# Second node pass of a two-layer graph network: x1 in eight copies, psU copied by ScalarE, the last normalisation on GpSimd

## The chip, the cores and the metric

One core of a Trainium2 chip runs one program. Its engines are TensorE (PE; PEld is its weight load), VectorE (DVE), ScalarE (ACT), GpSimd (POOL) and SyncE (SP), each with its own queue of instructions, and they wait for each other by semaphores. The metric is the device time of one execution in microseconds; lower is better.

## The reference

A residual and normalised SAGE layer is followed by a residual and normalised layer with edge features, over 50000 nodes of 256 features and 12500 edges sorted by target. The part that the change touches is the last: everything after `aggr`.

```python
# layer 1: h = relu(mean_in(x) @ W1l.T + b1 + x @ W1r.T); z = mean_in(h) @ W2l.T + b2 + h @ W2r.T
x = _layernorm(x + z)                       # x1 in the kernel
# layer 2
e = relu(raw @ W_e1.T + b_e1) @ W_e2.T + b_e2
edge_emb = (e * (polarity + 0.01)) @ W_le.T + b_le
msg = relu(x[src] + edge_emb)
aggr = segment_sum(msg, dst, num_segments=N)
h = (x + aggr) @ W_g1.T + b_g1
hn = (h - mean(h)) * rsqrt(var(h) + 1e-5) * ln_g + ln_b
out = _layernorm(x + relu(hn) @ W_g2.T + b_g2)
```

## The kernel before, in words

The program runs six stages one after the other, with a barrier between them. setup loads and splits weights. edge0 and edge1 go over 49 batches of 256 edges for the first layer. dense1 goes over the nodes and writes x1. edge2 goes over the edges for the second layer. dense2 goes over the nodes again and writes the output. A node stage has 98 groups of 512 nodes, four tiles of 128 (J). An fp32 product is made of three matmuls in the faster fp32r format, with a high and a low part of each operand (product): hi*hi, hi*lo, lo*hi.

dense2 for group k does this, with its stage names:

- SyncE: load reads the slots (which row of agg_tab each node has) and x1[k]; load_again, four steps later, reads the same x1 rows a second time, into x1b, for the residual. Its wait is for the sum of an older group.
- GpSimd: gather issues four indirect DMAs, one for each tile, that bring the aggregates into ag. root("u") and root("o") compute 1/sqrt(var + eps) by a power, and minus the mean times it (shift), for the inner and for the last normalisation.
- TensorE: turn_y transposes x1 and ag into psY, where they add up. u_rows(0), u_rows(1) multiply by W_g1 into psU. turn_hn transposes the normalised rows hn into psN. o_rows(0), o_rows(1) multiply by W_g2 into psO, with b_g2 added by one more matmul for each tile.
- ScalarE: y_hi copies psY to the high part, norm("u") makes hn, h_hi applies gain, bias and relu while it copies psN twice, norm("o") makes the output rows o, and store issues their DMA.
- VectorE: y_lo and h_lo make the low parts, total("u") adds b_g1 to psU, total("o") adds x1b to psO, stats and variance give mean and variance.

The order on each engine is written out by hand: pipelined(eng, n, stages) takes (stage, lag) pairs, and in step i runs each stage for group i - lag in the order of the list. It emits a peeled head, a hardware loop over two groups, and a peeled tail. A buffer has two copies (two), taken in turn; psY, psU, psN and psO have one each and fill PSUM. upto and landed compute the semaphore value of group k, with back or a shift for an older one.

The lists of dense2 before are these (lag behind the name):

```python
sp:   [(load, 0), (load_again, 4)]
pool: [(root("u"), 3), (root("o"), 7), (gather, 0)]
pe:   [(o_rows(1), 6), (turn_hn, 4), (u_rows(0), 1), (o_rows(0), 5), (u_rows(1), 1), (turn_y, 0)]
act:  [(store, 7), (h_hi_, 4), (norm("u", us, hn), 2), (y_hi_, 0), (norm("o", os_, o), 6)]
```

In the profile's names x_tab is x1_tab, f_x is f_x1, and digits of buffers are left out.

## Time and profile before

| | us |
|---|---|
| median of 3 runs | 3848.29 (3824.62 to 3851.39) |
| profiled execution | 3843.57, its span 3841.8 |

The page's slices (40 of 96 us) show the stages: dense1 in slices 9 to 24, edge2 in 25 to 27, dense2 from 28 on.

```profile
PE   3666688979999999999999997886888888888887
DVE  5666477755555555555555554664777777777777
ACT  0000233323333333333333333443666666666666
POOL 4665455524445444454545453444555555555554
PEclk7888899989999999999999998998999999899988
DMA  5877444445555555455554553554666666566554
```

A digit is the busy share of the slice in tenths, and PEclk the clock that TensorE was granted in tenths of full speed. "issue" as a releaser means that the engine waited for nothing that the profile shows. Times of the rows below are microseconds from the span's start.

### The profile page before, as it was taken

To read this page: it belongs to the slowest core of one execution; us is meant where nothing else is said; L and a number is where in the kernel's file an instruction comes from. 1 tells how busy PE (TensorE), PEld (TensorE's weight loads), DVE (VectorE), ACT (ScalarE), POOL (GpSimd) and SP (SyncE) were. 2 spreads that over 40 slices of the span, in tenths; PEclk is the share of its full clock that TensorE was granted. 3 is DMA by queue.
4 is the path that set the end of the run, shared out by engine and by line. 5 is a ranking of instruction groups with operands and counts; after the bars stand their busy time and mean duration, and the time that the engine had idled before them with its cause. 6 is when DMAs were issued, how large, how long until landed. Compare 5 with 4: busy or idle time off the path is not lost. (4 is left out here: it accounts for less than half of the span.)

```text
span 3841.8 us, 73339 instructions
## 1 busy us (share of the span) xinstructions
PE 3171.4 (83%) x22259; PEld 2924.3 (76%) x22259; DVE 2407.7 (63%) x5479; ACT 1564.9 (41%) x2598; POOL 1958.6 (51%) x1972
## 2 busy tenths in 40 slices
PE   3666688979999999999999997886888888888887
PEld 2454688878888888888888887776788777877877
DVE  5666477755555555555555554664777777777777
ACT  0000233323333333333333333443666666666666
POOL 4665455524445444454545453444555555555554
PEclk7888899989999999999999998998999999899988
DMA  5877444445555555455554553554666666566554
GB/s 152 247 247 247 134 144 147 148 133 165 165 169 175 166 168 165 167 164 169 170 179 165 164 170 123 158 161 135 171 173 175 176 175 178 170 174 177 173 168 150
DMA packets 307608, 648.73 MB, mean 169 GB/s; under 512 B 90730, under 2 KB 168944, under 8 KB 307568
## 3 DMA queue, kind: packets, MB, share of 16 engines
q0 software_dynamic: 73696, 257.08, 25.0%
q1 hardware_dynamic: 139008, 198.44, 16.4%
q10 hardware_dynamic: 94864, 192.70, 13.7%
q8 instruction: 21, 0.34, 0.0%
q14 instruction: 19, 0.16, 0.0%
HBM read 454.88 MB, written 193.18 MB: 169 GB/s over the span
## 5 line engine op out<-in xcount | busy, mean ns | idle before, releaser
L840 ACT ACTIVATE d_hT_hi<-d_psH 128x512 fp32r<-128x512 f32 x392 | 234.6, 599 | 883.2 <-PE d_psH L140 883.2
L777 POOL TENSOR_TENSOR d_xb<-d_pq,d_x 128x1024 f32<-128x1024 f32 x98 | 233.0, 2378 | 578.7 <-DMA d_pq<-pq_tab,d_slot 377.6
L1152 POOL DMA_INDIRECT f_ag<-agg_tab,f_slot x392 | 400.2, 1021 | 217.7 <-DMA f_slot<-slot_tab 108.4
L769 POOL DMA_INDIRECT d_pq<-pq_tab,d_slot x392 | 398.5, 1017 | 201.4 <-issue 112.0
L869 DVE SCALAR_TENSOR_TENSOR d_hT_lo<-d_psH,d_hT_hi 128x512 fp32r<-128x512 f32 x392 | 271.0, 691 | 317.4 <-ACT d_hT_hi L840 312.6
L137 PE MATMUL d_psZ<-w2r_hi,d_hT_hi 128*128 128x256 f32 x1568 | 388.0, 280 | 0.0
L138 PE MATMUL d_psZ<-w2r_lo,d_hT_hi 128*128 128x256 f32 x1568 | 387.9, 281 | 0.0
L146 PE MATMUL d_psH<-ident,d_pq 128*128 128x128 f32 x1568 | 245.4, 280 | 133.0 <-DMA d_pq<-pq_tab,d_slot 133.0
L137 PE MATMUL d_psH<-d_xT_hi,w1r_hi 128*128 128x512 f32 x784 | 349.0, 445 | 0.0
L146 PEld LDWEIGHTS d_psH<-ident,d_pq 128*128 128x128 f32 x1568 | 189.6, 143 | 179.0 <-issue 144.0
L880 DVE TENSOR_TENSOR d_zs<-d_psZ,d_xb 128x512 f32<-128x512 f32 x196 | 135.6, 692 | 296.2 <-PE d_psZ L140 296.2
L146 PE MATMUL f_psY<-ident,f_x 128*128 128x128 f32 x784 | 147.9, 321 | 205.6 <-issue 158.7
L138 PE MATMUL d_psH<-d_xT_lo,w1r_hi 128*128 128x512 f32 x784 | 316.3, 403 | 0.0
L137 PEld LDWEIGHTS d_psZ<-w2r_hi,d_hT_hi 128*128 128x128 f32 x1568 | 295.5, 188 | 8.6
L138 PEld LDWEIGHTS d_psZ<-w2r_lo,d_hT_hi 128*128 128x128 f32 x1568 | 295.2, 188 | 8.2
L1261 DVE TENSOR_TENSOR f_yT_lo<-f_psY,f_yT_hi 128x1024 fp32r<-128x1024 f32 x98 | 119.4, 1218 | 261.2 <-ACT f_yT_hi L1219 261.0
L146 PEld LDWEIGHTS f_psY<-ident,f_x 128*128 128x128 f32 x784 | 109.6, 166 | 216.8 <-issue 216.7
L140 PE MATMUL d_psH<-d_xT_hi,w1r_lo 128*128 128x512 f32 x784 | 249.4, 400 | 0.0
L140 PE MATMUL d_psZ<-w2r_hi,d_hT_lo 128*128 128x256 f32 x1568 | 248.8, 280 | 0.0
L1219 ACT ACTIVATE f_yT_hi<-f_psY 128x1024 fp32r<-128x1024 f32 x98 | 100.6, 1026 | 333.0 <-PE f_psY L146 333.0
L137 PE MATMUL f_psU<-wg_hi,f_yT_hi 128*128 128x256 f32 x784 | 212.8, 293 | 21.3 <-issue 10.7
L137 PE MATMUL f_psO<-wg_hi,f_hT_hi 128*128 128x256 f32 x784 | 217.6, 296 | 0.0
(187 smaller groups left out, 9645.7 us busy)
## 6 DMA issues: line engine op xcount, KB each, us to landing
d_x<-in_x SPq DMA_DIRECT2D x98, 512.0 KB
x_tab<-d_x ACTq DMA_DIRECT2D x98, 512.0 KB
f_x<-x_tab SPq DMA_DIRECT2D x98, 512.0 KB
f_x1b<-x_tab SPq DMA_DIRECT2D x98, 512.0 KB
out_rows<-f_o ACTq DMA_DIRECT2D x98, 512.0 KB, 5.5
p_tab<-e_p ACTq DMA_DIRECT2D x49, 512.0 KB, 4.5
pq_tab<-e_p ACTq DMA_DIRECT2D x49, 512.0 KB, 5.9
e_line<-in_dst_line SPq DMA_DIRECT2D x144, 128.5 KB
```

Of the source, the lines that this page charges most:

```text
L137: pe.matmul(ps, left(0, k), right(0, k), start=(fresh and k == 0), stop=False, skip_group_check=skip)
L138: pe.matmul(ps, left(0, k), right(1, k), start=False, stop=False, skip_group_check=skip)
L140: final = pe.matmul(ps, left(1, k), right(0, k), start=False, stop=(k == n_k - 1), skip_group_check=skip)
L146: return pe.matmul(ps, tile, ident, start=fresh, stop=closed, is_transpose=True, skip_group_check=True)
L769: pool.indirect_dma_start(out=pq[u][:, j, :], out_offset=None, in_=pq_tab, in_offset=at(slot[u][:, j:j + 1]), bounds_check=bound, oob_is_e ...
L777: pool.tensor_tensor(xb[u][:], pq[u][:, :, HID:HID + D], x[u][:], ALU.add).then_inc(xb_ok, 1)
L840: act.activation(hT[0][u][:, m, :], psH[m % 2][:], ACT.Relu).then_inc(h_hi, 1)
L869: dve.scalar_tensor_tensor(out=hT[1][u][:, m, :], in0=psH[m % 2][:], scalar=0.0, in1=fl(hT[0][u][:, m, :]), op0=ALU.max, op1=ALU.subtract) ...
L880: dve.tensor_tensor(zs[u][:, j:j + 2, :], psZ[u][:].rearrange("p (j d) -> p j d", j=J)[:, j:j + 2, :], xb[u][:, j:j + 2, :], ALU.add).then ...
L1152: pool.indirect_dma_start(out=ag[u][:, j, :], out_offset=None, in_=agg_tab, in_offset=at(slot[u][:, j:j + 1]), bounds_check=bound, oob_is_ ...
L1219: act.activation(yT[0][u][:], psY[:].rearrange("p (c n) -> p c n", c=KD), ACT.Identity).then_inc(y_hi, 1)
L1261: dve.tensor_tensor(yT[1][u][:], psY[:].rearrange("p (c n) -> p c n", c=KD), fl(yT[0][u][:]), ALU.subtract).then_inc(y_lo, 1)
```

## The change

In dense2:

- x1 has eight copies, is loaded once (three steps behind the slot load in SyncE's list) and stays for the residual; x1b and its load go.
- slot, ag and o have four copies each.
- b_g1 is added by a matmul as b_g2 was; ScalarE copies psU into us (keep_u), in place of VectorE's total("u").
- norm("o") goes from ScalarE to GpSimd as norm_o: four tensor_scalar (subtract the mean, multiply by the root), so that root_o has no shift to make.
- the lists of all engines are rearranged.

In all stages the hardware loop turns over eight groups instead of two (TURN), with head and tail peeled accordingly. Weights that only the earlier stages use are released ahead of dense1.

```diff
+TURN = 8
...
-    head = 2 * (-(-(top + 2) // 2))
-    tail = head + (n - head) // 2 * 2
+    head = TURN * (-(-top // TURN) + 1)
+    tail = head + (n - head) // TURN * TURN
...
-    with eng.Fori(head // 2, tail // 2) as pair:
-        for i in range(2):
+    with eng.Fori(head // TURN, tail // TURN) as turn:
+        for i in range(TURN):
...
-        x1 = two("x1", ROWS)
-        slot = two("slot", [P, J], I32)
-        ag = two("ag", ROWS)
+        x1 = ring(8, "x1", ROWS)
+        slot = ring(4, "slot", [P, J], I32)
+        ag = ring(4, "ag", ROWS)
...
-        x1b = two("x1b", ROWS)
-        os_ = two("os", ROWS)
-        o = two("o", ROWS)
+        os_ = ring(2, "os", ROWS)
+        o = ring(4, "o", ROWS)
...
-            def load(k, u):
-                sp.wait_ge(ag_in[u], landed(k, 1, J))
+            def load_slot(k, u):
+                sp.wait_ge(ag_in[u], landed(k, u, 1, J, ring=4))
                 sp.dma_start(slot[u][:], rows(slot_v, k, u)).then_inc(slot_in[u], 16)
-                sp.wait_ge(y_ps, upto(k, u, 2))
+
+            def load_x1(k, u):
+                sp.wait_ge(summed["o"], upto(k, u, 8, 2))
                 sp.dma_start(flat(x1[u]), rows(x1_v, k, u)).then_inc(x1_in[u], 16)
...
-            def load_again(k, u):
-                sp.wait_ge(summed["o"], upto(k, u, 2, 2))
-                sp.dma_start(flat(x1b[u]), rows(x1_v, k, u)).then_inc(res_in[u], 16)
-
-            pipelined(sp, NG, [(load, 0), (load_again, 4)])
+            pipelined(sp, NG, [(load_x1, 3), (load_slot, 0)])
...
             def gather(k, u):
-                pool.wait_ge(slot_in[u], landed(k))
-                pool.wait_ge(y_ps, upto(k, u, 2))
+                pool.wait_ge(slot_in[u], landed(k, u, ring=4))
+                pool.wait_ge(y_ps, upto(k, u, 4))
...
+            def norm_o(k, u):
+                _, mv, _, rs, _ = LN["o"]
+                pool.wait_ge(rooted["o"], upto(k, u))
+                pool.wait_ge(o_out[u], landed(k, u, 1, ring=4))
+                pool.sem_inc(waited, 1)
+                for j in range(J):
+                    final = pool.tensor_scalar(o[u][:, j, :], os_[u][:, j, :], mv[u][:, j, 0:1], rs[u][:, j:j + 1],
+                                               ALU.subtract, ALU.mult)
+                final.then_inc(normed["o"], 1)
...
-            pipelined(pool, NG, [(root("u"), 3), (root("o"), 7), (gather, 0)])
+            pipelined(pool, NG, [(gather, 0), (root_o, 7), (norm_o, 7), (root_u, 3)])
...
-                            if n == "o":
-                                pe.matmul(bank[:, j * D:(j + 1) * D], bias2[0][:], bias2[1][:], start=True, stop=False)
+                            pe.matmul(bank[:, j * D:(j + 1) * D], ones2[:], bias2[n][:], start=True, stop=False)
...
-            pipelined(pe, NG, [(o_rows(1), 6), (turn_hn, 4), (u_rows(0), 1), (o_rows(0), 5),
-                               (u_rows(1), 1), (turn_y, 0)])
+            pipelined(pe, NG, [(o_rows(1), 6), (turn_y, 0), (turn_hn, 4), (o_rows(0), 5), (u_rows(0), 1),
+                              (u_rows(1), 1)])
...
+            def keep_u(half):
+                def stage(k, u):
+                    j = 2 * half
+                    act.wait_ge(row_ps["u"], upto(k, u, 0, 2, half + 1))
+                    act.wait_ge(normed["u"], upto(k, u, 2))
+                    act.activation(us[u][:, j:j + 2, :], psU[:].rearrange("p (j d) -> p j d", j=J)[:, j:j + 2, :],
+                                   ACT.Identity).then_inc(summed["u"], 1)
                 return stage
...
-            pipelined(act, NG, [(store, 7), (h_hi_, 4), (norm("u", us, hn), 2), (y_hi_, 0), (norm("o", os_, o), 6)])
-            all_landed(act, o_out, NG)
+            pipelined(act, NG, [(store, 8), (h_hi_, 5), (keep_u(0), 2), (keep_u(1), 2), (norm_u, 3), (y_hi_, 0)])
+            all_landed(act, o_out, NG, ring=4)
...
-            pipelined(dve, NG, [(stats("u", us, 1), 2), (y_lo_, 1), (total("o", psO, os_, 1), 6), (variance("u"), 2),
-                                (stats("o", os_, 1), 6), (total("u", psU, us, 0), 1), (stats("u", us, 0), 1),
-                                (total("o", psO, os_, 0), 5), (variance("o"), 6), (total("u", psU, us, 1), 1), (h_lo_, 4),
-                                (stats("o", os_, 0), 5)])
+            pipelined(dve, NG, [(stats("o", os_, 1), 6), (variance("o"), 6), (stats("u", us, 1), 2),
+                               (variance("u"), 2), (total_o(0), 5), (y_lo_, 0), (stats("o", os_, 0), 5),
+                               (stats("u", us, 0), 1), (h_lo_, 4), (total_o(1), 5)])
```

What stands in GpSimd's queue inside the loop of dense2, before: the gathers of one group (line 1152), then both roots, each with its shift, then the gathers of the next. ISA and REGISTER_ALU rows set registers for the waits.

```order
L1152 DMA f_ag0<-agg_tab,f_slot0 128x256 x4
L1160 ISA
L1161 REGISTER_ALU
L1162 TENSOR_TENSOR f_u_rs0<-f_u_ve0,minus_half 128x4
L1164 TENSOR_TENSOR f_u_shift0<-f_u_shift0,f_u_rs0 128x4
L1160 ISA
L1161 REGISTER_ALU
L1162 TENSOR_TENSOR f_o_rs0<-f_o_ve0,minus_half 128x4
L1164 TENSOR_TENSOR f_o_shift0<-f_o_shift0,f_o_rs0 128x4
L1152 DMA f_ag1<-agg_tab,f_slot1 128x256 x4
```

And now, in the changed kernel, from one group's gathers (line 1167) to the next:

```order
L1164 REGISTER_ALU
L1167 DMA f_ag1<-agg_tab,f_slot1 128x256 x4
L1181 REGISTER_ALU
L1182 REGISTER_ALU
L1183 TENSOR_TENSOR f_o_rs0<-f_o_ve0,minus_half 128x4
L1191 TENSOR_SCALAR f_o2<-f_os0,f_o_mv0,f_o_rs0 128x256 x4
L1173 REGISTER_ALU
L1174 REGISTER_ALU
L1175 TENSOR_TENSOR f_u_rs0<-f_u_ve0,minus_half 128x4
L1177 TENSOR_TENSOR f_u_shift0<-f_u_shift0,f_u_rs0 128x4
L1164 REGISTER_ALU
```

The order of the two roots is turned round, f_o_shift is gone, and four tensor_scalar stand between them, each set writing another of the four copies of f_o.

TensorE's queue around turn_y (psY), before: it is the last work of a step, behind the second half of u_rows (psU) and ahead of o_rows (psO).

```order
L137 MATMUL f_psU<-wg_hi,f_yT_hi 128x256
L138 MATMUL f_psU<-wg_lo,f_yT_hi 128x256
L140 MATMUL f_psU<-wg_hi,f_yT_lo 128x256 x2
L1172 ISA
L1173 REGISTER_ALU
L1174 REGISTER_ALU
L146 MATMUL f_psY<-ident,f_x 128x128 x4
L146 MATMUL f_psY<-ident,f_ag 128x128 x4
L146 MATMUL f_psY<-ident,f_x 128x128 x4
L146 MATMUL f_psY<-ident,f_ag 128x128 x4
L1198 REGISTER_ALU
L1201 MATMUL f_psO<-bg_rows,two_rows 128x256
```

And now:

```order
L146 MATMUL f_psO<-wg_hi,f_hT_lo 128x256 x2
L1202 REGISTER_ALU
L152 MATMUL f_psY<-ident,f_x 128x128 x4
L152 MATMUL f_psY<-ident,f_ag 128x128 x4
L152 MATMUL f_psY<-ident,f_x 128x128 x4
L152 MATMUL f_psY<-ident,f_ag 128x128 x4
L1213 REGISTER_ALU
L152 MATMUL f_psN<-ident,f_hn 128x128 x8
L1226 REGISTER_ALU
L1228 MATMUL f_psO<-o_bias,two_rows 128x256
```

turn_y stands second in a step, behind o_rows(1), with turn_hn (psN) right behind it.

ScalarE's queue for one step before, from one store of the output to the next group's norm("o"):

```order
L1250 DMA out_rows<-f_o0 128x1024
L1223 REGISTER_ALU
L1229 ACTIVATE f_hf<-f_psN,ln_b_col,ln_g_col 128x512
L1230 ACTIVATE f_hT_hi1<-f_psN,ln_b_col,ln_g_col 128x512
L1229 ACTIVATE f_hf<-f_psN,ln_b_col,ln_g_col 128x512
L1230 ACTIVATE f_hT_hi1<-f_psN,ln_b_col,ln_g_col 128x512
L1237 REGISTER_ALU
L1243 ACTIVATE f_hn1<-f_us1,f_u_shift1,f_u_rs1 128x256 x4
L1217 REGISTER_ALU
L1219 ACTIVATE f_yT_hi1<-f_psY 128x1024
L1237 REGISTER_ALU
L1243 ACTIVATE f_o1<-f_os1,f_o_shift1,f_o_rs1 128x256 x4
```

And now, in one step behind its store:

```order
L1256 ACTIVATE f_hf<-f_psN,ln_b_col,ln_g_col 128x512
L1257 ACTIVATE f_hT_hi0<-f_psN,ln_b_col,ln_g_col 128x512
L1256 ACTIVATE f_hf<-f_psN,ln_b_col,ln_g_col 128x512
L1257 ACTIVATE f_hT_hi0<-f_psN,ln_b_col,ln_g_col 128x512
L1272 REGISTER_ALU
L1274 ACTIVATE f_us1<-f_psU 128x512
L1272 REGISTER_ALU
L1274 ACTIVATE f_us1<-f_psU 128x512
L1262 REGISTER_ALU
L1265 ACTIVATE f_hn0<-f_us0,f_u_shift0,f_u_rs0 128x256 x4
L1244 REGISTER_ALU
L1246 ACTIVATE f_yT_hi1<-f_psY 128x1024
```

The four activations that wrote f_o are gone, and two that copy psU stand ahead of norm_u.

## Rows read from the trace of the kernel before

**Rows 1.** Table by stage: busy time (instructions), TensorE's granted clock, DMA busy share.

```profile
core 0: us, PE busy (x) PEld busy (x) DVE busy (x) ACT busy (x) POOL busy (x), PEclk, DMA share, GB/s
...
830.00:2375.00 1545.00, 1399.85 (x9408) 1262.69 (x9408) 853.64 (x1667) 529.20 (x882) 751.87 (x686) 0.98 0.51 166
...
2632.00:3842.00 1210.00, 971.72 (x7448) 943.67 (x7448) 875.42 (x2548) 763.97 (x1274) 681.11 (x784) 0.91 0.59 170
```

**Rows 2.** Tile view of f_psY: duration min/median/max in ns, first and last start.

```profile
L146 PE MATMUL f_psY<-ident,f_x x784: 270/273/470, 2641.1 to 3796.1; 128*128 128x128 f32 x196
```

**Rows 3.** Waits from 2700 to 3780: who waited for whom, total us, times, longest.

```profile
PE f_psY L146 <- issue: 156.2, 40, 6.0
...
POOL f_ag L1152 <- DMA f_slot<-slot_tab: 91.9, 58, 3.7
```

**Rows 4.** Timeline, 3199 to 3215: start, duration, instruction [idle before <-releaser].

```profile
3201.11 0.46 PEld L146 LDWEIGHTS f_psY<-ident,f_x 128*128 128x128 f32 x4
...
3201.26 0.16 DVE L1301 TENSOR_SCALAR f_o_ve<-f_o_mv 128x4 f32<-128x4 f32 x1
...
3201.58 1.01 POOL L1162 TENSOR_TENSOR f_o_rs<-f_o_ve,minus_half 128x4 f32<-128x4 f32 x1 [2.66 <-DVE f_o_ve L1301]
...
3202.02 1.22 DVE L1267 TENSOR_TENSOR f_hT_lo<-f_hf,f_hT_hi 128x1024 fp32r<-128x1024 f32 x1
...
3202.67 0.63 POOL L1164 TENSOR_TENSOR f_o_shift<-f_o_shift,f_o_rs 128x4 f32<-128x4 f32 x1
3202.85 0.19 PEld L1201 LDWEIGHTS f_psO<-bg_rows,two_rows 128*128 128x128 f32 x1
...
3203.45 1.08 POOL L1152 DMA_INDIRECT f_ag<-agg_tab,f_slot  x1 [0.16 <-issue]
...
3207.31 0.19 PEld L1201 LDWEIGHTS f_psO<-bg_rows,two_rows 128*128 128x128 f32 x1
...
3207.44 1.00 POOL L1152 DMA_INDIRECT f_ag<-agg_tab,f_slot  x1 [0.30 <-issue]
...
3208.96 0.19 PEld L137 LDWEIGHTS f_psU<-wg_hi,f_yT_hi 128*128 128x128 f32 x1
...
3214.48 0.63 PE L146 MATMUL f_psY<-ident,f_x 128*128 128x128 f32 x4 [3.84 <-issue]
```

**Rows 5.** Timeline of GpSimd from 3250 to 3259.

```profile
3250.13 1.08 POOL L1152 DMA_INDIRECT f_ag<-agg_tab,f_slot  x1 [1.32 <-DMA f_slot<-slot_tab]
...
3255.13 1.09 POOL L1162 TENSOR_TENSOR f_u_rs<-f_u_ve,minus_half 128x4 f32<-128x4 f32 x1
...
3256.46 1.01 POOL L1162 TENSOR_TENSOR f_o_rs<-f_o_ve,minus_half 128x4 f32<-128x4 f32 x1
3257.55 0.56 POOL L1164 TENSOR_TENSOR f_o_shift<-f_o_shift,f_o_rs 128x4 f32<-128x4 f32 x1
3258.47 1.08 POOL L1152 DMA_INDIRECT f_ag<-agg_tab,f_slot  x1 [0.36 <-issue]
```

**Rows 6.** Instruction groups, 2700 to 3780: busy us, mean ns | idle before.

```profile
L1243 ACT ACTIVATE f_o<-f_os,f_o_shift,f_o_rs 128x256 f32<-128x256 f32 x360 | 186.0, 590 | 0.0
...
L1277 DVE TENSOR_TENSOR f_us<-f_psU,bg_row 128x512 f32<-128x512 f32 x179 | 123.8, 691 | 4.6 <-PE f_psU L140 4.3
...
L1164 POOL TENSOR_TENSOR f_o_shift<-f_o_shift,f_o_rs 128x4 f32<-128x4 f32 x89 | 54.4, 611 | 7.0
...
L1164 POOL TENSOR_TENSOR f_u_shift<-f_u_shift,f_u_rs 128x4 f32<-128x4 f32 x90 | 18.0, 200 | 7.1
```

**Rows 7.** Instruction groups of GpSimd, whole run: other operations with rows of 256.

```profile
L777 POOL TENSOR_TENSOR d_xb<-d_pq,d_x 128x1024 f32<-128x1024 f32 x98 | 233.0, 2378 | 578.7 <-DMA d_pq<-pq_tab,d_slot 377.6 <-DVE d_zs L880 201.1
...
L273 POOL MEMSET s_zeros<- 128x256 f32 x1 | 0.3, 311 | 0.0
```

**Rows 8.** Costliest groups of the page: a ScalarE copy out of PSUM.

```profile
L840 ACT ACTIVATE d_hT_hi<-d_psH 128x512 fp32r<-128x512 f32 x392 | 234.6, 599 | 883.2 <-PE d_psH L140 883.2
```

**Rows 9.** DMA queues of the page: the larger of the two that load instructions.

```profile
q8 instruction: 21, 0.34, 0.0%
```

More of the change, by code:

```diff
@@ L42, in sem, with ring @@
         return self.held[-1]
+    def ring(self, name, n):
+        return [self.sem(f"{name}{u}") for u in range(n)] * (TURN // n)
     def two(self, name):
-        return [self.sem(f"{name}{u}") for u in range(2)]
+        return self.ring(name, 2)
     def clear(self):
@@ L55, in sb, with ring @@
         return ctx.enter_context(nc.sbuf_tensor(prefix + name, shape, dt))
-    def two(name, shape, dt=F32):
-        return [sb(f"{name}{u}", shape, dt) for u in range(2)]
+    def ring(n, name, shape, dt=F32):
+        return [sb(f"{name}{u}", shape, dt) for u in range(n)] * (TURN // n)
     def ps(name, width=512):
         return ctx.enter_context(nc.psum_tensor(prefix + name, [P, width], F32))
-    return sb, two, ps, Signals(nc, ctx, prefix)
+    return sb, ring, ps, Signals(nc, ctx, prefix)
 def fl(ap):
@@ L103, in upto, with landed, all_landed @@
     if isinstance(k, int):
-        return max(per * (2 * k + u - back) + part, 0) if 2 * k + u >= back else 0
-    return per * 2 * k + per * (u - back) + part
-def landed(k, back=0, n=1):
-    return max(16 * n * (k - back + 1), 0) if isinstance(k, int) else 16 * n * (k - back + 1)
-def all_landed(eng, sems, n, per=1):
-    for u in range(2):
-        eng.wait_ge(sems[u], 16 * per * len(range(u, n, 2)))
+        return max(per * (TURN * k + u - back) + part, 0) if TURN * k + u >= back else 0
+    return per * TURN * k + per * (u - back) + part
+def landed(k, u, before=0, n=1, ring=2):
+    value = TURN // ring * k + u // ring - before + 1
+    return 16 * n * (max(value, 0) if isinstance(k, int) else value)
+def all_landed(eng, sems, n, per=1, ring=2):
+    for u in range(ring):
+        eng.wait_ge(sems[u], 16 * per * len(range(u, n, ring)))
 def item_rows(tab, k, u, n):
-    return tab[bass.ds((2 * k + u) * n, n), :]
+    return tab[bass.ds((TURN * k + u) * n, n), :]
 def by_part(rows):
@@ L213, in setup @@
         pol_t = sb("pol_t", (P, P))
-        bg2_hi = sb("bg2_hi", (P, D), F32R)
-        bg2_lo = sb("bg2_lo", (P, D))
+        bg = {n: sb(n + "_bg", (P, D)) for n in "uo"}
+        bg_hi = sb("bg_hi", (P, D), F32R)
+        bg_lo = sb("bg_lo", (P, D))
         no_slot = sb("no_slot", (P, NPAD // P), I32)
@@ L1084, in _, with dense2 @@
             pipelined(dve, NB, [(scan, 4), (keeps, 2), (scaled, 0), (r_lo_, 2), (rp_lo_, 1)])
-def dense2(nc, W, B, bias2, cols, ident, minus_half, slot_tab, x1_tab, agg_tab, out):
+def dense2(nc, W, ones2, bias2, cols, ident, minus_half, slot_tab, x1_tab, agg_tab, out):
     ctx = ExitStack()
     with ctx:
-        sb, two, ps, S = tools(nc, ctx, "f_")
+        sb, ring, ps, S = tools(nc, ctx, "f_")
         sem = S.sem
@@ L1154, in gather, with root_u, root_o @@
                                             bounds_check=bound, oob_is_err=False).then_inc(ag_in[u], 16)
[L1156 to L1167 removed]
+            def root_u(k, u):
+                _, _, ve, rs, shift = LN["u"]
+                pool.wait_ge(var_ok["u"], upto(k, u))
+                pool.wait_ge(normed["u"], upto(k, u, 2))
+                pool.tensor_tensor(rs[u][:], ve[u][:], minus_half[:], ALU.pow).then_inc(rooted["u"], 1)
+                pool.wait_ge(rooted["u"], upto(k, u))
+                pool.tensor_tensor(shift[u][:], shift[u][:], rs[u][:], ALU.mult).then_inc(rstd["u"], 1)
+            def root_o(k, u):
+                _, _, ve, rs, _ = LN["o"]
+                pool.wait_ge(var_ok["o"], upto(k, u))
+                pool.wait_ge(normed["o"], upto(k, u, 2))
+                pool.tensor_tensor(rs[u][:], ve[u][:], minus_half[:], ALU.pow).then_inc(rooted["o"], 1)
+            def norm_o(k, u):
[8 more added lines that the diff above has]
+            pipelined(pool, NG, [(gather, 0), (root_o, 7), (norm_o, 7), (root_u, 3)])
         @block.tensor
```

317 lines of the change are left out of this document (155 added, 162 removed).

## Prediction

> **What bounds the kernel now.** I read the table by stage first [rows 1]. The second node pass (dense2, buffers f_) takes 1210 us for 98 groups of 512 nodes. TensorE is the fullest engine in it, but at 80%, and its granted clock is 0.91 where the first node pass, with 91% busy, has 0.98. The tile view of psY gives the pace: 97 steps from 2641.1 to 3796.0, so 11.91 us a group [rows 2].
>
> The waits say where TensorE stands still [rows 3]: 156 us in 40 stretches before turn_y, with no releaser shown. The timeline names one [rows 4]. At 3214.48 turn_y starts after 3.84 us of idle. Its last gather of ag was issued from 3207.44 to 3208.44, so it started 6.0 us after that issue's end; landing is what fits. That set of gathers began only at 3203.45, because GpSimd's queue has root("o") ahead of gather, and that waited for VectorE's variance (f_o_ve at 3201.26; GpSimd starts at 3201.58). In other groups GpSimd waits for the slot load (91.9 us in 58 times [rows 3]). SyncE had that load behind a wait for an older group's sum. With two buffers of ag a gather can't run further ahead anyway.
>
> TensorE's work in a group, read off at full clock in [rows 4]: turn_y 1.74 (3201.11 to 3202.85), half of o_rows 1.65 for 14 matmuls (3207.31 to 3208.96), so 0.118 each, half of u_rows, 12 at that pace, 1.41, and turn_hn, with half of turn_y's transposes, 0.87 by estimate. That is 1.74 + 0.87 + 2.82 + 3.30 = 8.73 us. The rest of 11.91 is idle time and slow clock: busy time is 971.7 / 98 = 9.9 a group [rows 1].
>
> **The change, part by part.**
>
> *Gather first, four buffers of ag and slot, x1 eight deep.* Gather(k) now waits for turn_y(k-4) and for a slot load whose buffer comes free four groups earlier, and has root_u(k-4) ahead of it on GpSimd instead of root_o(k-7). I check the closed loop that is left, in terms of a period T. From the end of o_rows(1) in one step of TensorE to turn_y two steps on lie: VectorE's sum, statistics and variance, 2.5; root_o 1.1, root_u 1.3, a gap of 0.4 and gathers of 5.0 [rows 5]; norm_o 2.0 (below); 6.0 to landing. (The 2.5: VectorE's 8.9 us a group, 875.42 / 98, less four sums of 0.69 [rows 6] and hT_lo and yT_lo at 1.2 leaves 3.7 for both norms, half of it for one.) Together 18.3 = 2T, so T is 9.2 or more, no tighter than TensorE's own work. The TensorE idle of about 2 us a group goes, apart from that.
>
> *x1 read once.* 98 loads of 512 KB go. The DMA engines are busy 0.59 of the pass [rows 1], so I price this at nothing in itself. The cover is that x1(k) is asked for after slot(k+2), which waits for ag(k-2), two groups ahead of need: 6 us to land against about 20. Without that cover a late x1 would cost up to 6 us a group.
>
> *Bias by TensorE.* Four more matmuls a group at 0.118 each: +0.47. TensorE's floor is 8.73 + 0.47 = 9.20 at full clock, 9.4 at the 0.98 of the first pass.
>
> *psU copied by ScalarE, norm_o taken off it.* ScalarE now has 763.97 / 98 = 7.8 us a group [rows 1]. It loses the four f_o, 186.0 / 90 = 2.07 [rows 6], and gains two 128x512 copies out of PSUM, 0.60 each by the same shape in the first pass [rows 8]: 6.9. VectorE loses two sums of 0.69 and a small multiply, from 8.9 to about 7.4. Both hide under TensorE's 9.2; the cover fails only if they rise by 2 us. The copies wait for psU, and h_hi, norm_u and y_hi queue behind them; y has most of a step of room before turn_y(k+1), as turn_y now stands early and u_rows last.
>
> *norm_o on GpSimd.* This is the term that decides. GpSimd in one round without a wait takes 8.34 us from gather to gather (3250.13 to 3258.47) [rows 5]. The changed one drops f_o_shift there, 0.56 and its wait of 0.06: 7.72. It adds four tensor_scalar of 128x256, a form the trace lacks on this engine. Below stands a memset of the same shape, 0.31, which reads nothing [rows 7]. Above stands the two-input addition: (2.378 - 0.200) / 1020 elements is 2.14 ns, so 0.74 for 256. I take the middle, 0.50, since it reads one operand where these read none and two: +2.0, so 9.7, between 8.95 and 10.7.
>
> To that comes contention. f_o_shift takes 0.61 on average and its twin f_u_shift 0.20 [rows 6]. In [rows 4] the slow one ends at 3203.30, as VectorE's hT_lo (two SBUF operands, 3202.02 to 3203.24) ends. norm_o reads SBUF for 2 us a group and will meet hT_lo sometimes. The bounds are 0 and hT_lo's whole 1.2; I take 0.2, half of what the small multiply lost. The Trainium skill's page "SBUF — State Buffer" (Who interferes with whom) says a VectorE instruction with two SBUF inputs contends with a GpSimd one that reads SBUF, and the first to start holds the port; the trace agrees with 0.61 against 0.20. By that rule alone the loss could be anything up to 1.2 a group, which the range above has already.
>
> The Trainium skill's page "GPSIMD Engine Reference" (Elementwise — side-by-side cycle accounting) speaks against this step: GpSimd is about twice slower than VectorE at elementwise work, 2.6 cycles an element with two inputs. The trace agrees for two inputs with its 2.14 ns. The page's best one-input loop is 1.8 cycles an element, by which 256 would take 0.38 and the sum for GpSimd would be 9.3.
>
> *Loops of eight groups.* The same instructions in the same order, with fewer branches. TensorE shows no idle at its loop's branch in the pass before, so I book no gain. Peeled steps rise from 10 to 16 and setup gets four small VectorE operations more: under 2 us. What instruction loading does is a rival.
>
> **Sum.** T = 9.7 + 0.2 = 9.9, above the 9.4 of TensorE and the 9.2 of the loop. 97 x (11.91 - 9.9) = 195 us. The profiled execution took 3843.6 (span 3841.8), so 3649; the median of the runs is 3848.3, 4.7 higher, which gives 3654.
>
> **The rivals.**
>
> 1. *TensorE stays the bound* (tensor_scalar 0.40 or less): T 9.4, 243 us, so 3605. For it: the memset's 0.31. Against: real reads and two per-partition operands.
>
> 2. *GpSimd is clearly the bound:* 0.74 each and up to 0.4 of contention give T 10.7 to 11.1, gain 117 to 79, so 3731 to 3769. For it: the two-input slope. TensorE would wait for ag again, now always for gathers started late.
>
> 3. *Larger loop bodies stall at the branch.* All instruction loading of the kernel before is 21 packets of 16 KB in one queue [rows 9], so its two-group loops ran without reloading. By the listing the largest TensorE loop grows from some 400 to some 1600 instructions. If each taken branch waits for a load with the 6 us that a gather takes, 10 turns in each node pass and 4 in each of three edge passes lose 192 us and nothing is won: about 3846. A tenth to a half of that is as possible, 3675 to 3750. The Trainium skill's page "Runtime: NRT & Kernel Launch" (Instruction fetch mechanics) says a taken branch out of the loaded window forces a fetch; the trace before shows no such load inside a loop, and by the page's size of TensorE's instruction memory the new loop still fits.
>
> 4. *Slower: the tensor_scalar has a large fixed price.* On this engine pow on 128x4 takes 1.01 [rows 4], with nearly no elements. If operands from SBUF per partition cost as much, each tensor_scalar takes 1.01 + 0.2 and T = 7.72 + 4.84 + 0.2 = 12.8: 97 x 0.9 = 87 us more, 3935. It turns slower from 1.0 each on. Against: the multiply of 128x4 takes 0.20 [rows 6], so it is pow itself that is dear.
>
> 5. *No change:* the gathers are no earlier, as root_u holds them as root_o did. By the loop above this needs 5 us more latency than the rows show.
>
> **How the numbers follow.** Forecast (T 9.6 to 10.3, so 3625 to 3695) 0.49; rival 1 0.17; rival 2 0.16; rival 3 0.08, half of it ending within 1%; rival 4 0.05; rival 5 0.05. The range runs from just below rival 1, 3592, to rival 2's upper end, 3770, and leaves out 0.15. A measurement of this kernel can tell about 1%, 38 us, from no change. Faster by more: 0.49 + 0.17 + 0.16 + 0.04 = 0.86. Within: 0.04 + 0.05 = 0.09. Slower: 0.05.
>
> **What would show it.** psY's first and last start 960 us apart (9.9 a step), TensorE's clock at 0.97 or more in the pass, and no idle before turn_y: the gather step is right. GpSimd at 95% or more of the pass with tensor_scalar near 0.5 us: the deciding term is right; if GpSimd waits for f_o_ve or f_u_ve each group, it is not the bound and rival 1 holds. f_us on ScalarE at 0.6 and more 128x256 bias matmuls at TensorE's usual cadence: those terms. Instruction packets inside 1000 to 2200 us would show rival 3, as would a first node pass that is longer than 1545 us. The prediction is wrong if tensor_scalar is above 0.75, or if a wait comes up that none of this names, such as TensorE waiting for h_lo or x1.

## The result, and the profile after

| | median us | range |
|---|---|---|
| before | 3849.84 | 3824.62 to 3860.8 |
| changed | 4044.68 | 4041.72 to 4054.63 |

The change makes the kernel slower: ratio 1.052, with a 95% interval of 1.047 to 1.058. Forecast was 3654 us, range 3592 to 3770.

The page's slices of the changed kernel (span 4042.7 us, profiled execution 4044.52 us), to set against those before the change:

```profile
PE   3666788889999999998998978877777878777776
...
ACT  0000233323333333333333334444444444444444
POOL 4654555434444444444454434468888888888888
PEclk7888899989999999999999989988888888888888
```

In the second node pass GpSimd goes from 5 to 8 tenths and ScalarE from 6 to 4. TensorE's granted clock falls instead of rising. The table by stage has the first node pass and the second, as [rows 1]:

```profile
core 0: us, PE busy (x) PEld busy (x) DVE busy (x) ACT busy (x) POOL busy (x), PEclk, DMA share, GB/s
...
840.00:2390.00 1550.00, 1405.59 (x9408) 1265.13 (x9408) 846.05 (x1666) 528.43 (x881) 751.92 (x686) 0.98 0.52 167
...
2650.00:4042.00 1392.00, 1084.48 (x7840) 1064.94 (x7840) 760.53 (x2254) 650.69 (x1078) 1182.84 (x1078) 0.86 0.44 111
```

The second pass grew from 1210 to 1392 us, and its clock went from 0.91 to 0.86. GpSimd is busy for 85% of it, without the gaps between the gathers it issues. The tile view of psY gives the new pace, as [rows 2] gave the old:

```profile
L152 PE MATMUL f_psY<-ident,f_x x784: 271/418/472, 2658.0 to 3979.2; 128*128 128x128 f32 x196
```

97 steps in 1321.2 us are 13.62 us a group, where it was 11.91. Median matmuls of 418 ns, against 273 in [rows 2], ran at the lower of the clock's two levels. They are the ones right behind TensorE's stops. The chain that ended last now runs through GpSimd (shares of the span by engine, and the head of those by line):

```profile
POOL 20%; issue 13%; PE 1%; POOLq 0%; ACT 0%; DMA 0%; DVE 0%; DVEq 0%; ACTq 0%
POOL f_o L1191 9%; POOL f_ag L1167 6%; POOL f_o_rs L1183 3%; POOL f_u_rs L1175 2%; POOL f_u_shift L1177 0%; PE f_psY L152 0%; DMA f_ag<-agg_tab,f_slot 0%; POOLq L1166 0%; PE f_psU L144 0%; PE f_psU L143 0%; PE f_psU L146 0%; ACT f_hn L1265 0%; POOLq L1189 0%; ACT f_hT_hi L1257 0%; PE f_psU L1228 0%
```

In the kernel before TensorE led that chain with 16%. The waits from 2720 to 3960 (who waited for whom, total us, times, longest), as [rows 3]:

```profile
ACT f_hn L1265 <- POOL f_u_shift L1177: 657.8, 88, 8.8
...
PE f_psY L152 <- DMA f_ag<-agg_tab,f_slot: 241.7, 81, 6.3
```

TensorE still stops ahead of turn_y, now openly for ag: 242 us in 81 stops, where 1080 us of the kernel before had 156 in 40 with no releaser shown. ScalarE waits for GpSimd's f_u_shift in every group. One round of GpSimd, as [rows 5] (with VectorE's hT_lo for comparison):

```profile
3305.29 1.16 POOL L1167 DMA_INDIRECT f_ag<-agg_tab,f_slot  x1 [0.64 <-issue]
...
3310.38 1.05 POOL L1183 TENSOR_TENSOR f_o_rs<-f_o_ve,minus_half 128x4 f32<-128x4 f32 x1
...
3311.53 1.21 DVE L1295 TENSOR_TENSOR f_hT_lo<-f_hf,f_hT_hi 128x1024 fp32r<-128x1024 f32 x1
3311.67 5.79 POOL L1191 TENSOR_SCALAR f_o<-f_os,f_o_mv,f_o_rs 128x256 f32<-128x256 f32 x4 [0.24 <-POOL f_o_rs L1183]
...
3317.43 1.01 POOL L1175 TENSOR_TENSOR f_u_rs<-f_u_ve,minus_half 128x4 f32<-128x4 f32 x1
...
3319.30 1.16 POOL L1167 DMA_INDIRECT f_ag<-agg_tab,f_slot  x1 [0.58 <-issue]
```

The round is 14.01 us, 5.79 of it the four tensor_scalar, which leaves 8.22 for all else. The 13.62 above is an average that has the first steps of the pass in it, in which the later stages don't run yet, so it lies a little below the round. The tile view of f_o has one of them as min/median/max in ns, and the group view gives means:

```profile
L1191 POOL TENSOR_SCALAR f_o<-f_os,f_o_mv,f_o_rs x340: 1208/1210/2223, 2706.4 to 3895.4; 128x256 f32<-128x256 f32 x170
```

```profile
L1191 POOL TENSOR_SCALAR f_o<-f_os,f_o_mv,f_o_rs 128x256 f32<-128x256 f32 x352 | 502.5, 1431 | 23.0 <-POOL f_o_rs L1183 22.9
...
L1274 ACT ACTIVATE f_us<-f_psU 128x512 f32<-128x512 f32 x176 | 95.4, 602 | 0.7 <-PE f_psU L146 0.7
```

An operation that meets nothing takes 1.21 us. In nearly every group one is held while hT_lo (3311.53 to 3312.74 above) runs, up to 2.22, so the mean is 1.43: of all 392 in the trace 91 take over 1.5 us, and each of them lies across an hT_lo, which but for one had started first.

### The profile page after: what moved, and what is told of

It reads as the page before. It is cut to its first block and busy times, and to the rows that moved or that the text cites. A ratio compares the mean times of both kernels' runs of the same rounds, so it can differ in the third digit from the quotient of the medians.

```text
span 4042.7 us, 69642 instructions
## 1 busy us (share of the span) xinstructions
PE 3300.4 (82%) x22651; PEld 3056.5 (76%) x22651; DVE 2287.3 (57%) x5189; ACT 1450.3 (36%) x2402; POOL 2462.2 (61%) x2266
## 5 line engine op out<-in xcount | busy, mean ns | idle before, releaser
L1191 POOL TENSOR_SCALAR f_o<-f_os,f_o_mv,f_o_rs 128x256 f32<-128x256 f32 x392 | 555.1, 1421 | 25.4 <-POOL f_o_rs L1183 25.3
L1265 ACT ACTIVATE f_hn<-f_us,f_u_shift,f_u_rs 128x256 f32<-128x256 f32 x392 | 203.8, 591 | 683.5 <-POOL f_u_shift L1177 683.5
L152 PE MATMUL f_psY<-ident,f_x 128*128 128x128 f32 x784 | 179.2, 372 | 287.7 <-DMA f_ag<-agg_tab,f_slot 259.5
L152 PEld LDWEIGHTS f_psY<-ident,f_x 128*128 128x128 f32 x784 | 129.5, 191 | 306.4 <-issue 306.3
L1302 DVE TENSOR_TENSOR f_os<-f_psO,f_x 128x512 f32<-128x512 f32 x196 | 134.7, 687 | 330.0 <-PE f_psO L146 329.7
L1313 DVE BATCH_NORM_STATS2 f_u_st<-f_us 128x6 f32<-128x256 f32 x392 | 147.4, 418 | 119.0 <-ACT f_us L1274 118.9
```

The lines of the kernel that those rows point to most:

```text
L152: return pe.matmul(ps, tile, ident, start=fresh, stop=closed, is_transpose=True, skip_group_check=True)
L1191: final = pool.tensor_scalar(o[u][:, j, :], os_[u][:, j, :], mv[u][:, j, 0:1], rs[u][:, j:j + 1], ALU.subtract, ALU.mult)
L1265: final = act.activation(hn[u][:, j, :], us[u][:, j, :], ACT.Identity, bias=shift[u][:, j:j + 1], scale=rs[u][:, j:j + 1])
L1313: dve.bn_stats(st[u][:, i, :], kept[u][:, i, :])
```

## The experiments

Each kernel ran beside the kernel before on the same chip, and a ratio is against that. T is the step of psY in the second node pass: last start less first, over 97. The first steps are in it, which are shorter.

| kernel | median us | ratio (95% interval) | T, us |
|---|---|---|---|
| changed | 4044.7 | 1.052 (1.047 to 1.058) | 13.62 |
| norm_act | 3608.3 | 0.939 (0.934 to 0.943) | 9.17 |
| norm_dve | 3740.9 | 0.971 (0.966 to 0.976) | 10.36 |
| turn8_only | 3897.4 | 1.014 (1.011 to 1.018) | 12.16 |
| prices | 4014.2 | one run, no ratio | 13.19 |
| norm_act2 | 3573.4 | 0.926 (0.923 to 0.929) | 9.17 |
| ag_two | 3690.7 | 0.957 (0.953 to 0.961) | 10.01 |
| half_pool | 3791.9 | 0.983 (0.979 to 0.986) | 10.97 |
| u_dve | 3572.4 | 0.927 (0.924 to 0.931) | 8.78 |
| best | 3561.8 | 0.917 (0.913 to 0.921) | 8.79 |
| gather_first | 4447.5 | 1.146 (1.141 to 1.152) | 17.88 |
| x1_twice | 3678.7 | 0.947 (0.943 to 0.952) | 9.65 |

The last three ran on a chip where the kernel before took 3880 us, against 3848 and 3856 for the others, so their ratios are what compares. T compares too: u_dve and best have the same second pass, and 8.78 and 8.79.

### norm_act: the last normalisation back on ScalarE

```diff
-            pipelined(pool, NG, [(gather, 0), (root_o, 7), (norm_o, 7), (root_u, 3)])
+            pipelined(pool, NG, [(gather, 0), (root_o, 7), (root_u, 3)])
...
+            def norm_o(k, u):
+                _, _, _, rs, shift = LN["o"]
+                act.wait_ge(rstd["o"], upto(k, u))
+                act.wait_ge(o_out[u], landed(k, u, 1, ring=4))
+                for j in range(J):
+                    final = act.activation(o[u][:, j, :], os_[u][:, j, :], ACT.Identity,
+                                           bias=shift[u][:, j:j + 1], scale=rs[u][:, j:j + 1])
+                final.then_inc(normed["o"], 1)
...
-            pipelined(act, NG, [(store, 8), (h_hi_, 5), (keep_u(0), 2), (keep_u(1), 2), (norm_u, 3), (y_hi_, 0)])
+            pipelined(act, NG, [(store, 8), (h_hi_, 5), (keep_u(0), 2), (keep_u(1), 2), (norm_u, 3), (y_hi_, 0), (norm_o, 7)])
```

> The changed kernel with the last normalisation back on ScalarE (four activations behind y_hi, shift computed by GpSimd again); all else of the change stays. Theory (GpSimd's tensor_scalar sets the period of 13.6 us in the second node pass): GpSimd's round falls to about 8.3 us, TensorE's 9.2 to 9.5 becomes the bound, the pass loses 97 x 4.1 = 400 us, so about 3640 us; TensorE's clock in the pass back at 0.95 or more. Rival (the new order of the lists or the single x1 load costs the time, GpSimd is merely full): the pass stays at 12 us a group or more, 3870 us or more. Second rival (ScalarE, now 9.0 us a group, takes over with its waits): 10 to 10.5 us a group, 3700 to 3740.

It took 3608.25 us (3604.11 to 3613.47). In the table by stage, for 2760 to 3500, TensorE (the first number behind the length) is busy all of the time, at a clock of 1.00, and psY's view gives 9.17 us a group:

```profile
2760.00:3500.00 740.00, 739.98 (x6374) 739.78 (x6373) 604.03 (x1915) 685.32 (x1196) 585.65 (x639) 1.00 0.59 170
```

```profile
L152 PE MATMUL f_psY<-ident,f_x x784: 270/272/445, 2667.4 to 3557.2; 128*128 128x128 f32 x196
```

That is 32 us under the 3640 expected. One part of the change, undone, turns 5% slower into 6% faster. The rest of the rearrangement works: the stops before turn_y are gone and the slow clock with them.

### norm_dve: the same operations on VectorE

```diff
-                               (variance("u"), 2), (total_o(0), 5), (y_lo_, 0), (stats("o", os_, 0), 5),
+                               (variance("u"), 2), (norm_o, 7), (total_o(0), 5), (y_lo_, 0), (stats("o", os_, 0), 5),
```

norm_o keeps its four tensor_scalar and operands, issued by VectorE.

> The same four tensor_scalar with the same operands, moved from GpSimd's queue to VectorE's, ahead of the sum of psO. Theory (the operation is dear on GpSimd only): 0.3 us each or less on VectorE, whose work rises from 7.4 to about 8.5 us a group; TensorE is the bound at 9.3 to 9.6 us, about 3640. Rival (the operation with two operands per partition is dear on any engine, 1.2 us): VectorE's work becomes 12 us a group, 3850 or more. Rival (VectorE's operations on SBUF hold back GpSimd's gathers): gathers take longer than 1.04 us each, and the period is above 10 us.

It took 3740.88 us, T 10.36. Groups of VectorE and of GpSimd, 2700 to 3600 (busy us, mean ns | idle before):

```profile
L1292 DVE TENSOR_SCALAR f_o<-f_os,f_o_mv,f_o_rs 128x256 f32<-128x256 f32 x328 | 112.9, 407 | 0.0
```

```profile
L1167 POOL DMA_INDIRECT f_ag<-agg_tab,f_slot x344 | 411.7, 1197 | 140.1 <-issue 140.1
```

The form costs 0.41 us there, a third of GpSimd's 1.21, so neither the operands nor the form are dear in themselves. The time of the theory (3640) missed, and so did the first rival's 3850. The second rival had named gathers above 1.04 us and a period above 10, and both came true: gathers take 1.20. Its reason doesn't hold all the same, for norm_act, at 9.17 us a group, has gathers as long. Their mean in norm_act (1225 ns, 2760 to 3500), and one of them beside an hT_lo:

```profile
L1167 POOL DMA_INDIRECT f_ag<-agg_tab,f_slot x319 | 390.7, 1225 | 130.9 <-issue 130.9
```

```profile
3305.53 1.21 DVE L1296 TENSOR_TENSOR f_hT_lo<-f_hf,f_hT_hi 128x1024 fp32r<-128x1024 f32 x1
3305.65 1.95 POOL L1167 DMA_INDIRECT f_ag<-agg_tab,f_slot  x1 [0.30 <-issue]
```

A gather that starts behind hT_lo is held as the tensor_scalar is (1.95 us instead of 1.00), in both kernels. What norm_dve has more is a wait, 2760 to 3500:

```profile
ACT f_hf L1246 <- DVE f_o L1292: 278.8, 70, 4.3
```

ScalarE stands still 4.0 us a group until VectorE has done norm_o: its store of the output waits for that at the head of its step, and h_hi stands behind the store. That points to its place in the queues more than to its price. No run tries another place, so how much of the 1.2 us over norm_act it would bring back stays open.

### prices: what the form costs on GpSimd

```diff
-                for j in range(J):
-                    final = pool.tensor_scalar(o[u][:, j, :], os_[u][:, j, :], mv[u][:, j, 0:1], rs[u][:, j:j + 1],
-                                               ALU.subtract, ALU.mult)
+                pool.tensor_scalar(o[u][:, 0, :], os_[u][:, 0, :], 0.5, None, ALU.subtract)
+                pool.tensor_scalar(o[u][:, 1, :], os_[u][:, 1, :], mv[u][:, 1, 0:1], None, ALU.subtract)
+                for c in range(2):
+                    pool.tensor_scalar(o[u][:, 2, c * P:(c + 1) * P], os_[u][:, 2, c * P:(c + 1) * P],
+                                       mv[u][:, 2, 0:1], rs[u][:, 2:3], ALU.subtract, ALU.mult)
+                final = pool.tensor_scalar(o[u][:, 3, :], os_[u][:, 3, :], 0.5, 2.0, ALU.subtract, ALU.mult)
```

> The changed kernel with the last normalisation replaced by five GpSimd operations that price the form (the output is then not the normalisation): an immediate subtrahend and one operation; one operand per partition and one operation; two operands per partition on 128 elements, twice; two immediates on 256. Known: two operands per partition on 256 elements take 1.20 us when nothing contends. If the price is per element (a slow loop), the 128-wide ones take 0.65 and the ones with fewer operands keep 1.0 or more. If it is a fixed price of operands per partition, the 128-wide ones take 1.1, one operand 0.7, and immediates 0.4 to 0.5. If it is the second operation that is dear, the first two take 0.5 and the last 1.1.

The rows that this kernel writes are not the normalised ones; it serves for the prices alone.

Tile view of f_o (min/median/max in ns). L1190 is one operation with an immediate, L1191 one with an operand per partition, L1193 two of each on 128 elements, L1195 two immediates:

```profile
L1193 POOL TENSOR_SCALAR f_o<-f_os,f_o_mv,f_o_rs x174: 784/790/798, 2720.7 to 3895.8; 128x128 f32<-128x128 f32 x174
L1190 POOL TENSOR_SCALAR f_o<-f_os x87: 867/1787/1862, 2718.9 to 3892.3; 128x256 f32<-128x256 f32 x87
L1191 POOL TENSOR_SCALAR f_o<-f_os,f_o_mv x87: 907/910/914, 2719.8 to 3894.2; 128x256 f32<-128x256 f32 x87
L1195 POOL TENSOR_SCALAR f_o<-f_os x87: 1059/1061/1063, 2722.3 to 3896.6; 128x256 f32<-128x256 f32 x87
```

For L1190 the minimum counts, since it stands first and is the one that meets hT_lo. On 256 elements: 0.87 for one operation with an immediate, 0.91 with an operand per partition, 1.06 for two with immediates, 1.21 for two with operands. On 128, 0.79. So (1.21 - 0.79) / 128 is 3.3 ns an element, and the fixed part about 0.37 us. The price is mostly per element, as the first of the expected cases had it, though 128 elements cost 0.79 and not 0.65, and a single operation 0.87 to 0.91 and not 1.0. A second operation adds 0.19 with immediates and 0.30 with operands; no single feature of the form makes the price. Every variant lies above the 0.74 that the prediction had as the upper bound.

### half_pool: two tiles on GpSimd, two on ScalarE

```diff
-                for j in range(J):
+                for j in (0, 1):
                     final = pool.tensor_scalar(o[u][:, j, :], os_[u][:, j, :], mv[u][:, j, 0:1], rs[u][:, j:j + 1],
                                                ALU.subtract, ALU.mult)
```

> The changed kernel with two of the four tiles of the last normalisation on GpSimd (1.21 us each when nothing contends) and two on ScalarE, the shift computed by GpSimd. Theory (GpSimd's round is the period, 7.9 us without the four operations, and each adds 1.21): 7.9 + 0.3 + 2.4 = 10.6 us a group, up to 11.5 if one of the two meets hT_lo each time; 3750 to 3830 us, and GpSimd above 95% busy in the pass. Rival (it is not the round but the wait of norm_u behind all of norm_o that costs): with half the operations the wait fits into TensorE's slack and the period is 9.2 to 9.5, 3610 to 3640.

It took 3791.94 us (3786.31 to 3793.02), T 10.97, in the middle of what the round gives, and 150 us above the rival's 3610 to 3640. GpSimd counts as busy for 84% from 2760 to 3500 (620.9 of 740 us), not the expected 95%, as the gaps between its gathers are not counted.

```profile
L152 PE MATMUL f_psY<-ident,f_x x784: 270/273/472, 2670.7 to 3735.0; 128*128 128x128 f32 x196
```

Waits, 2760 to 3500:

```profile
ACT f_hn L1268 <- POOL f_u_shift L1178: 183.1, 66, 5.1
...
PE f_psY L152 <- DMA f_ag<-agg_tab,f_slot: 92.6, 52, 3.1
```

Zero, two and four tiles on GpSimd give 9.17, 10.97 and 13.62 us a group. ScalarE still waits for f_u_shift and TensorE for ag, less of both.

### turn8_only: the loop of eight alone

```diff
-TURN = 2
+TURN = 8
```

The kernel before, written with that constant in pipelined, upto and landed, and the second pass as it was.

> The kernel before with one part of the change: all loops turn over eight groups instead of two; the second node pass has its old buffers, lists and engines. In the changed kernel the second pass starts 17 us later than before, and 88 packets of instructions were loaded inside the first node pass's loop where the kernel before had none. Theory (reloading of TensorE's instructions at the branch costs a little): 10 to 40 us slower than before, with reload packets in both node passes. Rival (17 us is what the gathers' landing scatters): within 10 us of before.

1.4% slower, some 50 us, beyond the 40 of the theory. Inside the first node pass (1000 to 2200 us) the queue that loads instructions now moves these, where the kernel before had no such packet:

```profile
q8 instruction: 81, 1.33, 0.4%
```

TensorE's timeline has, seven times in that window and some 126 us apart, which is eight groups of 15.8, a stop like this, 2.0 to 3.7 us long:

```profile
1322.04 0.94 PE L152 MATMUL d_psH<-ident,d_pq 128*128 128x128 f32 x4 [2.55 <-issue]
```

The matmuls right behind such a stop run at the lower of the two clock levels. In many groups of this pass TensorE waits for d_pq at this place anyway, so a turn costs less than its stop: from first to last transpose the pass takes 1522 us, and 1506 in the kernel before.

The second pass has the larger part, T 12.16 against 11.91, which is 24 us. There another queue loads instructions (2700 to 3500; 2 packets in the kernel before), and VectorE stops, nine times from 2700 to 3780:

```profile
q14 instruction: 38, 0.31, 0.1%
```

```profile
DVE f_u_st L1308 <- issue: 30.5, 9, 3.9
```

The changed kernel has 9 such packets in its second pass and no such stop of VectorE, whose queue is shorter there; so the 24 us are no cost of the change. TensorE's loop of eight has 8 x 2 x 96 instructions (matmuls and weight loads) in the first pass, about 1600 with those that set registers, and 8 x 2 x 80 in the second, about 1300. In the second pass of norm_act only one packet was moved on TensorE's queue from 2860 to 3500 us, and TensorE had no idle time. The Trainium skill's page "Runtime: NRT & Kernel Launch" (Instruction fetch mechanics) says that a taken branch out of the loaded window forces a fetch; the trace agrees for the larger body, with stops of 2.0 to 3.7 us, and shows no fetch at the branch of the smaller one.

### norm_act2: loops of two groups in the first five stages

```diff
+    TURN = 2
...
+        TURN = 8
         dense2(nc, W, ones2, bias2, cols, ident, minus_half, slot_tab, x1_tab, agg_tab, out)
```

> The changed kernel with the last normalisation on ScalarE (3608 us in norm_act) and the loops of the first five stages turning over two groups again; the second node pass keeps its loop of eight. Theory (the loop of eight costs the first node pass 16 to 31 us and the edge passes up to 10, as its first to last transpose took 1506 us before, and 1516 to 1537 us in the five runs with eight): 20 to 40 us faster than norm_act, 3570 to 3590 us, with no instruction packet inside the first node pass. Rival (the difference is scatter between runs): within 10 us of 3608.

3573.35 us. First and last transpose of the first node pass, norm_act and then norm_act2:

```profile
L152 PE MATMUL d_psT<-ident,d_x x784: 270/272/474, 835.6 to 2372.7; 128*128 128x128 f32 x196
```

```profile
L152 PE MATMUL d_psT<-ident,d_x x784: 270/272/476, 841.8 to 2331.7; 128*128 128x128 f32 x196
```

1537 us became 1490: 47 us, or a little under 5 us a turn. The ratios, 0.939 and 0.926, say the same. These two are far apart, though: the nine profiles with loops of eight in the first pass have 1516 to 1538 us there, the four with loops of two 1486 to 1506. So the cost is 10 to 50 us, and this pair stands near its upper end.

### ag_two: two copies of slot and ag

```diff
-        slot = ring(4, "slot", [P, J], I32)
-        ag = ring(4, "ag", ROWS)
+        slot = ring(2, "slot", [P, J], I32)
+        ag = ring(2, "ag", ROWS)
```

> norm_act with two copies of ag and slot instead of four (gather waits for turn_y two groups back, the slot load for the gathers two groups back); the order of the lists stays. Theory of the copies (TensorE's idle before turn_y went because gathers run further ahead): the idle is back, 2 us a group, 10.5 to 11.5 us, 3740 to 3830. Theory of the order (it went because gather no longer stands behind root_o, and turn_y stands where its data are ready): from one turn_y to the one two groups on, 18.3 us hold the slot load (7), the gathers (5) and the landing (6), just so: within 1.5% of norm_act, 3600 to 3660.

3690.72 us, T 10.01, between both expectations and in neither. The wait that appeared, from 2760 to 3500, is not for ag:

```profile
PE f_psY L152 <- DMA f_x<-x_tab: 49.9, 53, 2.7
```

x1(k) stands behind slot(k+2) in SyncE's queue. With two copies that slot load waits for ag(k) to land, so x1(k) is asked for late. The copies of slot and ag together are worth 0.84 us a group.

### u_dve: b_g1 added by VectorE again

```diff
-            pipelined(act, NG, [(store, 8), (h_hi_, 5), (keep_u(0), 2), (keep_u(1), 2), (norm_u, 3), (y_hi_, 0), (norm_o, 7)])
+            pipelined(act, NG, [(store, 8), (h_hi_, 5), (norm_u, 3), (y_hi_, 0), (norm_o, 7)])
...
+            pipelined(dve, NG, [(total_u(1), 2), (stats("o", os_, 1), 6), (variance("o"), 6), (stats("u", us, 1), 2),
+                               (variance("u"), 2), (total_o(0), 5), (y_lo_, 0), (stats("o", os_, 0), 5),
+                               (total_u(0), 1), (h_lo_, 4), (stats("u", us, 0), 1), (total_o(1), 5)])
```

total_u is the sum of psU and b_g1 of the kernel before; the bias matmul for psU goes.

> norm_act with b_g1 added by VectorE again as it copies psU (two sums of 0.69 us a group), without the four bias matmuls on TensorE and the two copies on ScalarE. norm_act has TensorE busy for the whole of its 9.17 us a group. Theory (TensorE's work is the period now): 0.47 us a group less, 8.7 us, 3563 us, 45 us faster than norm_act. Rival (VectorE, from 7.5 to 8.9 us of work with its waits, takes over): 9.0 to 9.4 us a group, 3592 to 3631.

3572.44 us, and psY's view gives 8.78 us a group:

```profile
L152 PE MATMUL f_psY<-ident,f_x x784: 271/272/447, 2667.8 to 3519.6; 128*128 128x128 f32 x196
```

That is close to TensorE's own 8.73 of the prediction; the 3563 expected missed by 9 us. With TensorE as the bound, the bias matmuls cost 0.39 us a group and the relief of VectorE bought nothing.

### best: both together

The edits of u_dve and norm_act2 in one kernel.

> The two gains found so far in one kernel: u_dve (last normalisation on ScalarE, b_g1 added by VectorE; 8.78 us a group) and the loop of two groups in the first five stages (norm_act2, 35 us under norm_act). If they add up, being in different stages: 3572 - 35 = 3537 us, 3525 to 3550. If the scatter of the stages made one of them: 3560 or more.

Ratio 0.917 (0.913 to 0.921): 8.3% less than the kernel before, and 1.1% less than u_dve by the ratios. The absolute 3561.8 us misses the expected 3525 to 3550 and falls where the gains would not add up, but it is from the chip on which all was slower. By the ratios they do: 0.927 less the 1.3% of norm_act2 gives 0.915, and the trace has both, T 8.79 and 1486 us for the first pass's transposes.

### x1_twice: norm_act with x1 read again

```diff
-            pipelined(sp, NG, [(load_x1, 3), (load_slot, 0)])
+            pipelined(sp, NG, [(load_x1, 3), (load_slot, 0), (load_again, 7)])
```

> norm_act with x1 read a second time for the residual, as in the kernel before (98 loads of 512 KB more, each queued on SyncE behind the slot load and behind the wait for the sum of an older group). Theory (the single load is worth nothing in itself, TensorE is full): within 1% of norm_act, 3600 to 3645, DMA share of the pass up from 0.57 to 0.65. Rival (the single load gave part of the gain, by bandwidth or by SyncE's queue): 0.5 us a group or more, above 3655 us.

T 9.65 against 9.17, ratio 0.947 against 0.939. The table by stage (DMA share and GB/s are the last two) and the waits, 2760 to 3500:

```profile
2760.00:3500.00 740.00, 715.65 (x6073) 705.57 (x6072) 577.17 (x1817) 658.34 (x1139) 535.72 (x607) 1.00 0.84 216
```

```profile
PE f_psY L152 <- DMA f_x<-x_tab: 13.0, 25, 1.7
PE f_psY L152 <- DMA f_ag<-agg_tab,f_slot: 10.9, 14, 1.5
```

The share of the DMA engines is 0.84, where norm_act has 0.59 (0.65 was expected), and turn_y waits for x1 and ag. The time is 0.9% above norm_act's by the ratios, just within the theory's 1%, and the 0.48 us a group is the rival's 0.5: the single load is worth about that. Whether it is by bandwidth or by SyncE's queue this run doesn't separate.

### gather_first: the kernel before with one list changed

```diff
-            pipelined(pool, NG, [(root("u"), 3), (root("o"), 7), (gather, 0)])
+            pipelined(pool, NG, [(gather, 0), (root("u"), 3), (root("o"), 7)])
```

> The kernel before with one edit: in GpSimd's list of the second node pass gather stands ahead of the two roots. Theory of the prediction (root_o's wait for VectorE holds the gathers back, and that is TensorE's idle before turn_y): the gathers start up to 2.6 us sooner in every other group, 1 to 2 us a group, 3660 to 3760 us. Rival (with two copies and the slot load behind SyncE's wait for an older sum the gathers are as late as before): within 1%, 3810 to 3890 us, and GpSimd then waits for the slot load in nearly every group.

Neither: 4447.49 us, T 17.88. Waits, 2760 to 3500, and then SyncE's timeline ahead of a gather that starts at 3316.85, after 10.55 us of that wait:

```profile
POOL f_ag L1152 <- DMA f_slot<-slot_tab: 414.7, 40, 10.6
ACT f_hn L1243 <- POOL f_u_shift L1164: 397.5, 40, 11.5
```

```profile
3310.16 0.33 SPq L1139 DMA_DIRECT2D f_x1b<-x_tab  x1
3311.03 0.33 SPq L1133 DMA_DIRECT2D f_slot<-slot_tab  x1
```

The roots now stand behind gather, which waits for the slot load. That stands in SyncE's queue behind load_again (3310.16), which waits for the sum of an older group, by SyncE's own waits in the same window:

```profile
SPq L1139 <- DVE f_os L1277: 655.2, 40, 17.6
```

The sum needs the roots of a group before it to have gone through, so the wait became part of one long ring. With the queues of the changed kernel the same order works even with two copies of slot and ag (ag_two, 10.01). The likely difference is SyncE's queue, where no wait for a sum two groups back stands ahead of the slot load any more; no run changes that queue alone.

## Why the prediction was wrong

**The step that failed** is the price of tensor_scalar on GpSimd: "Above stands the two-input addition: [...] so 0.74 for 256. I take the middle, 0.50". It took 1.21 alone and 1.43 on average. The two-input addition was no upper bound: the run prices shows even one operation with an immediate at 0.87. Nor was the estimate of 0.38 us near it that the prediction worked out from the 1.8 cycles of the Trainium skill's page "GPSIMD Engine Reference" (Elementwise — side-by-side cycle accounting); the measurement decides. The sum had booked 4 x 0.50 and 0.2 for contention, 2.2 us a group; measured are 4 x 1.43 = 5.72, which is 3.5 more and makes T 13.4 of the measured 13.62. 97 x 3.5 = 340 us on top of 3654 give 3994. Of the 51 us that are left, the rest of T is about 19; the pass starts 17 us later than before (2658.0 against 2641.1), which holds what loops of eight, priced at nothing, cost in the earlier stages; and 18 us more lie behind the last turn_y (63.5 against 45.7). The prediction had under 2 us for setup and the peeled steps.

**The round of GpSimd** without that term was 0.5 us too short: 7.72 forecast, 14.01 - 5.79 = 8.22 measured. The prediction took away f_o_shift with its wait, but norm_o waits for f_o_rs in its place (0.24), and the gap ahead of the first gather is 0.58 where [rows 5] had 0.36. Together with the term that failed this gives the round: 9.9 + (5.79 - 2.2) + 0.5 = 14.0. GpSimd's place as what decides was right; half_pool and norm_act bear it out.

**Contention with hT_lo** was forecast at 0.2 us a group, between 0 and 1.2, and was 4 x (1.43 - 1.21) = 0.9. It depends on which of the two starts first: in half_pool the norm_o of a group mostly starts ahead of hT_lo, and only 11 of its 196 tensor_scalar take over 1.5 us.

**The gather step** held where it could be seen alone: norm_act has no idle time before turn_y, a clock of 1.00 and 9.17 us, against 9.20 at full clock. The mechanism as put, root_o ahead of gather, was only part: gather_first shows that moving it alone does harm, and ag_two that 0.84 us a group are owed to the copies.

**x1 read once** was priced at nothing, with the DMA engines' share of 0.59 as the reason. With TensorE as the bound it is worth about 0.5 us a group: the share was read in a pass that was slow for other reasons. 0.59 of 11.91 us is 7.0 us a group, which is 0.77 of 9.17, by estimate, and x1_twice has 0.84.

**The bias matmuls** were priced at 0.47 and cost 0.39 in u_dve. **Copies of psU on ScalarE** were 0.60 as forecast.

**The rivals.** Rival 4 had the right sign, its turning point (1.0 us each) and its chain: GpSimd over 12.3 us a group. Its price, 1.01 + 0.2 = 1.21, is even the measured one, but by luck: the cost is no fixed one of the instruction, as 128 elements take 0.79. Its 3935 was too low for the same reasons as above, contention (0.9 instead of 0.2), the round (8.22 instead of 7.72), and the start and end of the pass. 0.05 was too small a chance where no row had the form. Rival 3's reloads came true, but only for the larger body, and at 10 to 50 us in the first pass and not 192 in all. By the size in the Trainium skill's page "Runtime: NRT & Kernel Launch" (Instruction fetch mechanics) that loop had seemed to fit; the 81 packets of turn8_only show that it is loaded anew at each turn, and the measurement decides. Rival 1 describes norm_act: its 3605 was measured as 3608, without the term that it had assumed cheap. That the two are so near is in part chance, as rival 1 had T 9.4 and norm_act 9.17, with a second pass that starts 26 us later than before.
